# Message squares of a graph layer: ScalarE masks them tile by tile, VectorE adds the tiles up, and 16 one-column products a group go

## The diff under test

The 8 one-column products a group are taken out of `sums`. (They stand in the trace as 16 matmul records a group, since the operands are fp32.) ScalarE squares tile by tile with the tile's 0/1 column as a scale, in 8 instructions of 128x96 in place of one of 128x768. VectorE adds the 8 tiles of a group into `sqrow` by one reduce that reads with a stride, and `sqrow` into the running tile `sqsum` (128x96). In its step this comes last, for the group before. One product with a column of ones, in the output block, turns `sqsum` into the 96 sums of squares; three small scratch tiles move from `work[3]` to `work[0]`.

```diff
+        sqsum, sqrow = work[3][:, 0:F], work[3][:, F:2 * F]
...
-                        nc.scalar.activation(flat(sqbuf[r]), h32[r], ACT.Square).then_inc(q["sq"], 1)
+                        wait("sqr", g - 2)
+                        for u in range(U):
+                            last = nc.scalar.activation(sqbuf[r][:, u, :], h32[r][:, u * F:(u + 1) * F], ACT.Square, scale=w_all[:, g, u:u + 1])
+                        last.then_inc(q["sq"], 1)
...
-                link(nc.vector.memset(msq[:, :], 0.0))
+                link(nc.vector.memset(sqsum, 0.0))
...
+
+                    def add_squares(g, r):
+                        wait("sq", g)
                         wait("msq", g - 1)
-                        nc.vector.tensor_tensor(msq[:, :], msq[:, :], (ps6, ps7)[r][0:F, P:P + 1], ALU.add).then_inc(q["msq"], 1)
+                        nc.vector.tensor_reduce(sqrow, sqbuf[r].rearrange("p u f -> p f u"), AX.X, ALU.add).then_inc(q["sqr"], 1)
+                        wait("sqr", g)
+                        nc.vector.tensor_tensor(sqsum, sqsum, sqrow, ALU.add).then_inc(q["msq"], 1)
...
                         if g + 2 < NG:
                             transposed(g + 2, r)
+                        if g:
+                            add_squares(g - 1, 1 - r)
...
+                    add_squares(NG - 1, 1)
                     accumulate_sums(NG - 1, 1)
...
                         wait("relu", g)
-                        wait("sq", g)
-                        wait("msq", g - 2)
                         eng.wait_ge(acc_done, k * NG + NWG + g + 1)
                         ps = (ps6, ps7)[r]
                         for u in range(U):
-                            nc.tensor.matmul(ps[0:F, 0:WIN], h32[r][:, u * F:(u + 1) * F], oh32[s][:, u, :], start=(u == 0), stop=(u == U - 1))
-                        for u in range(U):
-                            last = nc.tensor.matmul(ps[0:F, P:P + 1], sqbuf[r][:, u, :], w_all[:, g, u:u + 1],
-                                                    start=(u == 0), stop=(u == U - 1))
+                            last = nc.tensor.matmul(ps[0:F, 0:WIN], h32[r][:, u * F:(u + 1) * F], oh32[s][:, u, :], start=(u == 0), stop=(u == U - 1))
                         last.then_inc(summed, 1)
...
-                batchnorm(eng, link, bcol(14), msq[:, :], E, "g_msg", "beta_msg", 0, 2)
+                eng.wait_ge(f_ext, 1)
+                batchnorm(eng, link, bcol(14), msq_ps, E, "g_msg", "beta_msg", 0, 2)
...
                 eng.sem_inc(f_T, 2)
+                nc.tensor.matmul(msq_ps, sqsum, one_col[:, 0:1], start=True, stop=True).then_inc(f_ext, 1)
```

More of the change, by code:

```diff
@@ L127, in build @@
         est = sb("est", [F, 2])
-        msq = sb("msq", [F, 1])
         crow = sb("crow", [1, F])
@@ L1938, in build @@
         assert NWG % NROW == 0
-        names = "oh ohb eaT eaTs ohT ohTs er ers pre hs relu sq msq".split()
+        names = "oh ohb eaT eaTs ohT ohTs er ers pre hs relu sq sqr msq".split()
         q = {name: sem(f"q_{name}") for name in names}
@@ L2179, in build @@
         ttf = [work[1][:, 0:CB * F].rearrange("p (b f) -> p b f", f=F), work[2][:, 0:CB * F].rearrange("p (b f) -> p b f", f=F)]
-        sums_scale, nodes_scale = work[3][0:F, 0:F], work[3][0:F + 2, F:2 * F]
-        scale_cols = work[3][0:F, 2 * F:3 * F + 2]
+        sums_scale, nodes_scale = work[0][0:F, 0:F], work[0][0:F + 2, F:2 * F]
+        scale_cols = work[0][0:F, 2 * F:3 * F + 2]
+        msq_ps = ps7[0:F, 0:1]
         with nc.Block() as block:
@@ L2211, in _ @@
                 link(nc.vector.tensor_scalar(sums_scale, ident[0:F, 0:F], bcol(0), None, ALU.mult))
-                eng.wait_ge(f_ext, 1)
+                eng.wait_ge(f_ext, 2)
                 link(nc.vector.tensor_copy(nodes_scale, ps6[0:F + 2, 0:F]))
```

## The computation

```python
def _mlp(h, W, b, gamma, beta):
    h = jax.nn.relu(h @ W + b)
    mu = jnp.mean(h, axis=0)
    var = jnp.mean(jnp.square(h - mu), axis=0)
    return gamma * (h - mu) * jax.lax.rsqrt(var + EPS) + beta
...
message = jnp.concatenate([x[row], x[col], edge_feat], axis=1)
message = _mlp(message, W_msg, b_msg, g_msg, beta_msg)
agg = jax.ops.segment_sum(message, col, num_segments=node_feat.shape[0])
return agg + node_feat
```

## The kernel as it stood

| what | before |
|---|---|
| time, median of 3 (lowest to highest) | 3607.0 us (3604.89 to 3607.89) |
| the profiled execution: its own time, its span | 3611.17 us, 3609.4 us |
| TensorE (PE) busy | 3084.8 us, 85% |
| VectorE (DVE) busy | 1718.6 us, 48% |
| ScalarE (ACT) busy | 1256.1 us, 35% |
| GpSimd (POOL) busy | 2358.8 us, 65% |
| mean granted TensorE clock | 0.835 of full |
| 2700 to 3500 us: clock granted | 0.68 to 0.70 |
| 3530 to 3609 us: clock granted | 0.50 |

### Its profile

How to read it: one execution, slowest core, us unless ns; L and a number is a source line. 1 busy time by engine, 2 the same in 40 slices (tenths; PEclk the granted TensorE clock), 3 DMA queues, 4 the chain that set the end, 5 groups by cost and what they waited for, 6 DMA issues and landing times. The chain is left out here.

```text
span 3609.4 us, 65659 instructions
## 1 busy us (share of the span) xinstructions
PE 3084.8 (85%) x24453; PEld 2689.5 (75%) x24453; DVE 1718.6 (48%) x5237; ACT 1256.1 (35%) x2134; POOL 2358.8 (65%) x2334
## 2 busy tenths in 40 slices
PE   1699997999699879978777778766999999999996
PEld 0377776787488668867666666655999999999996
DVE  6799993243333323346555555455433333333334
ACT  4555552001100100015545555544433333333334
POOL 3476554775767576746777777724777777777770
PEclk9699999999799889978888898866877676766765
DMA  4355455787578667841222222223222222222221
GB/s 150 122 182 195 179 194 184 268 280 259 188 239 279 236 206 240 282 139 37 47 43 48 43 47 44 44 70 90 46 45 44 45 45 45 45 45 45 45 45 31
DMA packets 165629, 438.97 MB, mean 122 GB/s; under 512 B 64521, under 2 KB 106546, under 8 KB 144966
## 3 DMA queue, kind: packets, MB, share of 16 engines
q1 hardware_dynamic: 91528, 303.25, 23.2%
q0 software_dynamic: 73792, 131.57, 15.8%
HBM read 341.21 MB, written 93.42 MB: 120 GB/s over the span
## 5 line engine op out<-in xcount | busy, mean ns | idle before, releaser
L1303 PE MATMUL ps<-arena 128*128 128x288 bf16 x7644 | 1103.5, 291 | 21.0 <-POOL arena L796 21.0
L815 POOL DMA_INDIRECT work_all<-parts_dram,idx_all x768 | 817.0, 1064 | 365.9 <-issue 224.6
L1963 POOL DMA_INDIRECT arena<-table,idx_all x832 | 795.0, 955 | 359.4 <-issue 252.7
L1303 PEld LDWEIGHTS ps<-arena 128*128 128x128 bf16 x7644 | 765.8, 100 | 219.4 <-POOL arena L796 24.7
L1430 POOL DMA_INDIRECT arena<-table,idx_all x576 | 574.1, 997 | 187.9 <-issue 174.9
L2136 PE MATMUL ps<-M,arena 96*128 96x96 f32 x1664 | 442.2, 365 | 28.3 <-DVE arena L2073 25.4
L2136 PEld LDWEIGHTS ps<-M,arena 96*128 96x128 f32 x1664 | 333.7, 249 | 30.2 <-issue 28.5
L1181 PE MATMUL ps<-arena,spare 128*128 128x245 bf16 x975 | 293.8, 308 | 27.5 <-ACT arena L871 18.2
L2067 DVE COPY arena<-ps 80x1024 bf16<-80x1024 bf16 x104 | 71.4, 687 | 488.9 <-PE ps L2122 488.9
L2138 PE MATMUL ps<-arena 80*128 80x96 bf16 x2496 | 302.9, 241 | 0.0
L871 ACT ACTIVATE arena<-ps 128x980 bf16<-128x980 f32 x234 | 231.2, 990 | 179.9 <-PE ps L1181 179.9
(11 more groups left out here) (381 smaller groups left out, 5113.0 us busy)
## 6 DMA issues: line engine op xcount, KB each, us to landing
arena<-blocks_dram SPq DMA_DIRECT2D x117, 1568.0 KB
blocks_dram<-arena SPq DMA_DIRECT2D x39, 1568.0 KB
arena<-table,idx_all POOLq DMA_INDIRECT x1408
parts_dram<-arena SPq DMA_DIRECT2D x28, 504.0 KB, 3.1
work_all<-parts_dram,idx_all POOLq DMA_INDIRECT x768
ea_dram<-arena SPq DMA_DIRECT2D x1, 4992.0 KB, 13.2
TAB<-ea_dram SPq DMA_DIRECT2D x13, 384.0 KB, 3.2
arena<-ea_dram SPq DMA_DIRECT2D x1, 4992.0 KB, 15.7
```

Of the source, the lines that this page charges most:

```text
L815: eng.indirect_dma_start(out=gat_rows[kk % 3][:, u, :], out_offset=None, in_=parts_dram[:, :], in_offset=bass.IndirectOffsetOnAxis(ap=idx_ ...
L1303: last = nc.tensor.matmul(apply_ps[n % 2], blk[m % 3][:, b, :], Hs[:, b, :], start=b == 0, stop=b == NB - 1)
L1963: eng.indirect_dma_start(out=rows[g % NROW][:, u, :], out_offset=None, in_=table[:, :], in_offset=bass.IndirectOffsetOnAxis(ap=idx_all[:, ...
```

## Timing with the edit

The kernel needs nearly the same time, 0.2% less.

| | before | after |
|---|---|---|
| time, median (lowest to highest) | 3606.36 us (3593.31 to 3621.55), 42 runs | 3601.62 us (3585.76 to 3613.66), 42 runs |
| profiled execution: its time, its span | 3611.17 us, 3609.4 us | 3603.6 us, 3601.9 us |
| PE busy | 3084.8 us | 2924.3 us |
| DVE busy | 1718.6 us | 1874.7 us |
| ACT busy | 1256.1 us | 1398.9 us |

The ratio after to before is 0.998, 95% interval 0.997 to 0.9989: 0.1 to 0.3% faster, 4 to 11 us. TensorE lost 160.5 us of work, VectorE gained 156 us and ScalarE 143 us, and the time moved by less than a tenth of any of these.

The account below looks back on a forecast made before the run. The prediction took GpSimd's 832 gathers, not TensorE, to bound the last layer's loop, so TensorE's saving becomes idle time. Only the last group's 2 us comes off 3607.0 us, giving 3605 us, range 3599 to 3611.

Parts of the forecast that it names:

- The loop ends with the gathers, TensorE's saving becomes idle time: Last layer's loop: GpSimd's 832 gathers, 1.26 us apart, set the pace; TensorE's 167 us saved over 104 groups becomes idle time.
- The shorter last group, about 2 us: Last group: products start about 0.85 us earlier, accumulation starts near 3536.2 instead of 3538.30, saving about 2 us.
- The sum, 3605 us: Whole kernel: 3607.0 us less 2 us for the last group gives 3605 us.
- likely case, within 0.2%: Whole kernel: time stays within 0.2% of before, chance 0.83.
- unlikely one, faster by more: Whole kernel: faster by over 0.2%, chance 0.08.
- only the last group shows a difference: Last layer's loop: the gathers hide the change in every group but the last, which saves about 2 us.
- its way to 3617 us: Last layer's loop: VectorE's new work stretches the gathers by 12 us more, ending at 3617 us; slower by over 0.2%, 0.09.
- the two ways that the prediction named to a gain of over 0.2%: TensorE on the path after all, or a higher clock in the output block, which starts at half clock; chance 0.08.
- have room in 10 us: Each group: ScalarE's 2.9 us for 0.84, VectorE's reduce of about 0.96 us and small add fit without holding up gathers.

## Review

### Why the prediction was right where it was, and what it missed

The main cause of the measured outcome: the gathers of GpSimd set the pace of the last layer's loop before and after, so 160 us less of TensorE's work moved the time by 4 to 11 us only. GpSimd issues 832 gathers of a median 0.944 us about 1.25 us apart and waited for readers 0.6 us in all before, 0.9 us after. Two runs show it from two sides. Making the gathers slower with TensorE's instructions unchanged (VectorE built the one-hot rows by one compare in place of eight, and it collides with the gathers) lengthened the way from first to last gather by 27.5 to 31.0 us and the kernel by 34 us. Halving the number of gathers shortened the unchanged kernel from 3608.7 to 3361.3 us, with TensorE at a higher granted clock (0.93 in place of 0.70).

- **The loop ends with the gathers, TensorE's saving becomes idle time: right.** TensorE's wait for the add of rows at the head of a group rose from 22 to 131 us of 800. Leaving out the squares on every engine gave 3599.75 us, a ratio of 0.9974 (0.9958 to 0.999), against 0.998 for the change.
- **The shorter last group, about 2 us: right, with two sizes off that cancelled.** From the start of the last gather to the output block it was 13.6 and 14.7 us in two profiles before, 11.7 us after, so 1.9 to 3.0 us. The chain was the one forecast: squares, reduce, small add, accumulation, with the products beside it. But the eight squares took 2.23 us together, not 2.9, and the reduce with its stride took 1.45 us, not 0.96, so that the sum of the chain came out near the forecast by luck.
- **The sum, 3605 us, missed two terms.** It took 2 us off where 4 to 11 us were measured, although the time of 3601.62 us lies in the range 3599 to 3611. The measured gain of 0.2% (0.1 to 0.3%) stands on the very border between the forecast's likely case, within 0.2%, and its unlikely one, faster by more. The step that failed is that "only the last group shows a difference". The first missing term is the stretch of the gathers: first to last took 1047.3 and 1043.8 us in two profiles before and 1039.3 us in one after, 4.5 to 8 us. The prediction had this term with the other sign, as its way to 3617 us. (It read about 10 us of stretch, then priced "as much again" at 832 x 0.015 = 12 us; no row gives the 0.015.) The 104 added reduces stretched nothing that shows: the changed kernel has 5 gathers over 1.0 us, the kernel before 22 and 15. The second term is the output block, 69.6 and 69.7 us before and 68.7 us after, 0.9 to 1.0 us. Together with the last group they make 8.5 to 10.8 us between the profiles, inside what the many runs measured. Neither of the two ways that the prediction named to a gain of over 0.2% was seen: GpSimd waited for no reader to speak of, and the clock granted in the output block was 0.50 before and after.
- **VectorE and ScalarE "have room in 10 us" for their new work: right for this pace alone.** With half the gathers left out, the change costs 139 us (3361.3 to 3500.3 us). VectorE's reduce and small add stand ahead of the add of rows that TensorE needs, and TensorE waits 0.9 us a group for it (2.1 us at most). The larger part goes along with the granted clock, 0.76 with the change and 0.93 without it: TensorE's busy time of a group was 7.7 us against 7.5, although 1.46 us of products had gone. With the old products kept on TensorE beside the new work the kernel took 3639.9 us, 33 us above before by the ratio of 1.0091, and GpSimd waited 18 us for readers. TensorE was near the limit, and its relief paid for the work that the change gave to the others.

The Trainium skill's page "SBUF — State Buffer", section "Who interferes with whom", says that a VectorE instruction with two SBUF inputs contends with a GpSimd instruction that reads SBUF, and that on trn2 a `tensor_reduce` never contends. The runs agree with both as far as they go: one compare with two SBUF inputs in place of the eight narrow ones raised the gathers over 1.0 us, which read their index list from SBUF, from 22 and 15 to 87, and with the reduce in the loop there were 5. The small add of the changed kernel has two SBUF inputs too, 0.26 us in each group, and behind its first use no gather of that kernel took over 1.02 us.

What stays open: why the changed kernel has fewer long gathers than the kernel before, with the same eight compares in each group. The profiles of before tie the long ones to groups in which VectorE did not wait for a transfer and its add of rows follows a copy directly. The changed kernel has 63 adds without a wait, 61 of them with the reduce and the small add in between, and no gather beside those took over 1.02 us. With the old products kept on TensorE beside the new work no add waited, and past the first steps the longest gather took 1.06 us. So TensorE's products alone are not what stretches them; that the reduce ahead of the add prevents it goes with the figures, but isn't shown. Nor was it tried what shortens the output block; it goes with the code and not with the execution, as the block took 68.7 us in three kernels with the change's code and 69.6 to 69.7 us in four profiles with the old one.

### What to carry to other kernels

A busy share of 97% is no proof of the limit: look for the engine whose instructions follow one another by issue alone, here GpSimd at 76%, and price a change on any other engine at what it does to the last group and to that engine's pace. Work that moves into another engine's idle time is free only as long as the present limit stands; before the gathers are made cheaper, the reduce's place in VectorE's order has to be looked at again. And the shape of a VectorE instruction can matter more than its length where GpSimd sets the pace: a compare that was 0.7 us shorter cost 34 us.

### What the runs showed of the hardware that was not expected

- A busy time of TensorE depends on the clock that it was granted. With the full gathers TensorE was busy 97% of the stretch from 2700 to 3500 us at a mean granted clock of 0.70; with half the gathers it was busy 99.8% of 2700 to 3200 us at 0.93, with the same instructions a group, and a group took 7.5 us in place of 10.1. So the 9.8 us of busy time a group, read at the lower clock, are no measure of what the engine needs: 7.5 us was enough. What lowered the clock isn't settled. With the change and half the gathers TensorE waited up to 2.1 us at the head of a group and got 0.76; in the two full kernels it waited 22 and 131 us of 800 and got 0.70 and 0.73. And with half the gathers in the kernel before the clock also fell where TensorE had not waited (columns: PE, PEld, DVE, ACT, POOL, granted clock, DMA share, GB/s):

```profile
2960.00:2965.00 5.00, 5.00 (x37) 5.00 (x35) 2.94 (x10) 3.31 (x4) 1.91 (x2) 0.50 0.09 21
```

  The Trainium skill's page "TensorE: Matmul & The Clock Gate", section "HAM oscillation — how this bites in real kernels", describes a clock that goes back and forth between its two levels where waits stand between groups of matmuls. The kernel before shows the back and forth, 0.50 to 1.00 of full in 5 us stretches between 2900 and 2980 us; the line above shows that here the clock falls without such a wait too.
- A gather of 0.94 us took 1.35 us, and up to 2.07 us, beside one fp32 compare of 128x640 with two SBUF operands that itself lasts 0.81 us. The longest is stretched by 1.13 us, more than the compare lasts, and ends 0.81 us behind it.
